# A sparse attention layer with a ternary FFN: units 3 and 4 rotated from PSUM, joined root powers, row-tile norms, and a new order of calls

## What was changed

Units 3 and 4 are no longer copied to SBUF by ScalarE: VectorE multiplies them with the tables straight from PSUM, and GpSimd adds and scales them. ScalarE scales units 0 and 1 and copies the past half of the second selection tile. The roots of units 8 to 10 and 11 to 13 are taken together. The bias row is split in four pieces; the query rows are loaded by the sync queue. ScalarE writes the residual into the output's bank in place of matmuls with the identity. Both LayerNorms run by row tile, each with its own power, the FFN's second layer is called by row tile, and the last rows are written by VectorE alone. The softcap buffer has three slots instead of two. All lists of calls are reordered.

```diff
-DIRECT = 3
-ROTATED_DVE = {0, 1, 2, 8, 9, 10, 11, 12, 13}
+DIRECT = 5
+ROTATED_DVE = {0, 1, 2, 3, 4, 8, 9, 10, 11, 12, 13}
 SUM_DVE = {0, 1}
-SCALED_COPY = {3, 4, 5, 6}
+SCALED_COPY = {5, 6}
 
 LATE_SCALES = {0: 7, 7: 13}
-SCALE_DVE = {0, 1, *LATE_SCALES.values()}
+SCALE_DVE = set(LATE_SCALES.values())
...
+CAPPED_SLOTS = 3
...
-            row_trig()
             first_up_weights()
             x_half(0)
             x_half(1)
+            row_trig()
+            causal()
             key_trig()
+            queries()
+            wq_rest(1)
             identity()
-            wq_rest(1)
-            causal()
+            off_diagonal()
             up_weights()
             wq_rest(2)
+            wq_rest(3)
+            wq_rest(4)
+            out_weights()
             gate_weights()
-            out_weights()
-            wq_rest(4)
-            wq_rest(3)
-            off_diagonal()
             distance()
+            ffn_weights()
             residual_rows()
-            ffn_weights()
...
-                    if i == 3:
-                        pe.wait_ge(bias_lo, 1)
+                    pe.wait_ge(bias_lo, piece)
...
-                pe.wait_ge(copied, j + 1)
+                pe.wait_ge(terms[3 + j], 3)
...
-                    pe.wait_ge(bias_lo, 2)
-
-                    pe.wait_ge(copied, NU - DIRECT)
+                    pe.wait_ge(layer_bias_lo, 1)
+
+                    pe.wait_ge(res_placed, 1)
                     mm(o_ps.rearrange("p (j d) -> p j d", j=NQT), onesr[:],
-                       brow[:, 0:DIM].unsqueeze(1).broadcast_to([P, NQT, DIM]), True, False)
+                       brow[:, 0:DIM].unsqueeze(1).broadcast_to([P, NQT, DIM]), False, False)
                 pe.wait_ge(yg_done, s + 1)
                 for j in range(NQT):
                     m = mm(o_ps[:, DIM * j:DIM * (j + 1)], yg[:, s % 2, P * j:P * (j + 1)], wo[:, s, :], False, s == HEADS - 1)
                 m.then_inc(out_mm, 1)
-
-            def residual():
-
-                pe.wait_ge(res_in, 16)
-                for j in range(NQT):
-                    mm(o_ps[:, DIM * j:DIM * (j + 1)], ident, res[:, j, :], False, False)
...
-            def second_layer(g):
+            def second_layer(g, j):
 
                 pe.wait_ge(hlo_done, g + 1)
-                for j in range(NQT):
-                    for part in range(2):
-                        m = mm(f_ps[j], hr[:, g % HSLOTS, part, P * j:P * (j + 1)], w2q[:, g, :], False, g == NF - 1)
-                    m.then_inc(f2_mm, 1)
+                for part in range(2):
+                    m = mm(f_ps[j], hr[:, g % HSLOTS, part, P * j:P * (j + 1)], w2q[:, g, :], False, part == 1 and g == NF - 1)
+                m.then_inc(f2_mm[j], 1)
...
+            latent(0)
             warm_up(6)
-            latent(0)
             latent(1)
             warm_up(6)
             project_keys(0)
             project_keys(1)
             project_first()
             project(3)
+            turn(0)
             project(4)
-            turn(0)
+            values_of(0)
+            turn(1)
+            turn(2)
             project_keys(5)
-            turn(1)
-            project(6)
-            turn(2)
             selection_scores(0)
             selection_scores(1)
+            project(6)
+            turn(3)
+            scores(0)
+            values_of(1)
             project(7)
-            values_of(0)
-            turn(3)
             project_keys(8)
-            scores(0)
+            turn(4)
+            values_of(2)
             project(9)
             project(10)
-            turn(4)
             project_keys(11)
-            values_of(1)
-            scores(1)
-            turn(5)
-            values_of(2)
+            values_of(3)
             project(12, 0)
             project(12, 1)
-            values_of(3)
-            scores(2)
+            turn(5)
             project(13)
             turn_mask(0)
             turn_mask(1)
-            scores(3)
+            scores(1)
             turn(6)
+            scores(2)
             values(0)
             values(1)
             turn(7)
             turn_y(0)
...
             gate(13)
-            turn_y(14)
             output(11)
             output(12)
             gate(14)
             turn_y(15)
-            layer_bias(0)
             output(13)
             gate(15)
-            residual()
             output(14)
             output(15)
             tail_bridge(12)
+            layer_bias(0)
             turn_x1()
+            second_residual(0)
             layer_bias(1)
-            second_residual(0)
             second_residual(1)
             first_layer(0, 0)
             first_layer(1, 0)
             first_layer(0, 1)
-            first_layer(2, 0)
             first_layer(1, 1)
             first_layer(3, 0)
+            first_layer(2, 0)
             first_layer(2, 1)
+            first_layer(3, 1)
             first_layer(4, 0)
-            first_layer(3, 1)
             first_layer(4, 1)
             first_layer(5, 0)
+            first_layer(6, 0)
             first_layer(5, 1)
-            first_layer(6, 0)
-            second_layer(0)
-            second_layer(1)
             first_layer(6, 1)
-            second_layer(2)
+            second_layer(0, 0)
+            second_layer(0, 1)
+            second_layer(1, 1)
+            second_layer(2, 1)
+            second_layer(1, 0)
+            second_layer(2, 0)
             first_layer(7, 0)
             first_layer(7, 1)
-            second_layer(3)
-            second_layer(4)
-            second_layer(5)
-            second_layer(6)
-            second_layer(7)
+            second_layer(3, 1)
+            second_layer(3, 0)
+            second_layer(4, 1)
+            second_layer(4, 0)
+            second_layer(5, 0)
+            second_layer(6, 0)
+            second_layer(7, 0)
+            second_layer(5, 1)
+            second_layer(6, 1)
+            second_layer(7, 1)
...
+            def scale_unit(i):
+
+                act.wait_ge(added[i], 1)
+                act.wait_ge(rstd_done, i + 1)
+                for n in range(unit_width(i)):
+                    o = qn[:, i % 2, HD * n:HD * (n + 1)]
+                    m = nc.scalar.activation(o, o, ACT.Identity, scale=rstd[:, i, n:n + 1])
+                m.then_inc(scaled[i], 1)
+
+            def past_selection():
+
+                act.wait_ge(sel_mm, 2)
+                w = P * STRIDE
+                nc.scalar.activation(work[:, SEL_AT[1]:SEL_AT[1] + w], ps[:, 1, 0:w], ACT.Copy).then_inc(sel_ready[1], 1)
...
+                    if s >= 2 * CAPPED_SLOTS:
+                        act.wait_ge(probs_done, s + 2 - 2 * CAPPED_SLOTS)
...
+            def place_residual():
+
+                act.wait_ge(res_in, 16)
+                act.wait_ge(copied, NU - DIRECT)
+                nc.scalar.activation(o_ps, res[:, :, :].rearrange("p j d -> p (j d)"), ACT.Copy).then_inc(res_placed, 1)
...
-            bias_high(True)
+            bias_high(0)
+            bias_high(1)
+            bias_high(2)
+            halve_gate_bias()
+            layer_bias_high()
+            bias_high(3)
             store_latent()
             measure(0)
             measure(1)
             measure(2)
+            scale_unit(0)
             measure(3)
+            scale_unit(1)
+            store_unit(0)
             measure(4)
-            store_unit(0)
+            store_unit(1)
+            store_unit(2)
+            store_values(0)
+            past_selection()
             measure(5)
-            store_unit(1)
-            copy_unit(3)
-            store_unit(2)
-            copy_unit(4)
             measure(6)
             copy_unit(5)
+            store_values(1)
+            copy_unit(6)
             measure(7)
-            store_values(0)
-            copy_unit(6)
+            measure(8)
             copy_unit(7)
-            measure(8)
-            halve_gate_bias()
             copy_unit(8)
...
-                    nc.vector.tensor_copy(work[:, at:at + w * j], ps[:, j, 0:w * j]).then_inc(sel_ready[j], 1)
+                    dve.wait_ge(sel_ready[j], 1)
...
+            def rows_in(n, j):
+                return f_ps[j] if n else r1[:, j, :]
+
+            def statistics(n, j):
+
+                if n:
+                    dve.wait_ge(f2_mm[j], NF)
+                else:
                     dve.wait_ge(out_mm, HEADS)
-                statistics(0, r1[:, j, :], j, st1_link)
-
-            def first_rows(j):
-                normalised(0, r1[:, j, :], j, x1[:, j, :], x1_done[j])
-
-            def first_half_out():
-                normalised(1, f_ps[0], 0, y[:, 0, :], y_done[0])
+                nc.vector.bn_stats(stats[:, n, j, :], rows_in(n, j)).then_inc(rows_measured[n][j], 1)
+
+            def deviation(n, j):
+
+                dve.wait_ge(rows_measured[n][j], 1)
+                nc.vector.bn_aggr(mv[:, n, j, :], stats[:, n, j, :]).then_inc(rows_joined[n][j], 1)
+                dve.wait_ge(rows_joined[n][j], 1)
```

(218 more changed lines are left out.)

276 lines of the change are left out of this document (125 added, 151 removed).

## The computation

```python
def _rmsnorm(x, w):
    return x * jax.lax.rsqrt(jnp.mean(x * x, axis=-1, keepdims=True) + EPS) * w
...
def _forward(x, w_q, b_q, w_down, b_down, w_up, b_up, w_o, b_o, qn_w, kn_w, gate_w, gate_b):
    q = (x @ w_q + b_q).reshape(b, t, HEADS, HEAD_DIM)      # 16 heads of 128
    kv = (x @ w_down + b_down) @ w_up + b_up                # latent of 64, 4 key/value heads
    ...
    q = _apply_rotary(_rmsnorm(q, qn_w), emb)
    k = _apply_rotary(_rmsnorm(k, kn_w), emb)
    ...
    s = jnp.einsum('bhqd,bhkd->bhqk', qs, ks) / math.sqrt(SEL_DIM)   # head 0, first 64 numbers
    s = jnp.where(tri, -jnp.inf, s)
    idx = jax.lax.top_k(s, SEL_TOPK)[1]                     # 64 keys of each query, for all heads
    ...
    scores = jnp.einsum('bhqd,bhkd->bhqk', q, k) / math.sqrt(HEAD_DIM)
    scores = jnp.tanh(scores / SOFTCAP) * SOFTCAP
    scores = scores + _alibi_bias(HEADS, t)[None] + amask
    y = jnp.einsum('bhqk,bhkd->bhqd', jax.nn.softmax(scores, axis=-1), v)
    gate = jax.nn.sigmoid(jnp.einsum('bhtd,hde->bhte', y, gate_w) + gate_b[None, :, None, :])
    y = (y * gate).transpose(0, 2, 1, 3).reshape(b, t, HEADS * HEAD_DIM)
    return y @ w_o + b_o
...
x = _layernorm(x + attention(x))                            # x: (4, 512, 256)
x = _layernorm(x + gelu(x @ ternary(w1).T + b1) @ ternary(w2).T + b2)
```

## The kernel as it stood

| what | value |
|---|---|
| time, median of 3 runs | 134.45 us (134.4 to 134.72) |
| the profiled execution's own time | 134.49 us |
| its span, slowest core (all cores) | 132.4 us (130.4 to 132.4) |
| TensorE matmul busy (weight loads) | 122.7 us, 93% (101.9 us, 77%) |
| VectorE, ScalarE, GpSimd busy | 91.0, 76.8, 69.5 us |
| VectorE busy, 30 to 50 us | 19.7 of 20 us |
| TensorE weight loads busy, 30 to 50 us | 12.9 of 20 us |
| TensorE matmul and weight loads busy, 60 to 110 us | 50.0 and 47.0 of 50 us |
| granted TensorE clock | 1.00 up to 125 us, 0.81 after |

### One profiled run, no edit

How to read it: one execution, slowest core, us unless ns; L and a number is a source line. 1 busy time by engine, 2 the same in 40 slices (tenths; PEclk the granted TensorE clock), 3 DMA queues, 4 the chain that set the end, 5 groups by cost and what they waited for, 6 DMA issues and landing times.

```text
span 132.4 us, 2338 instructions; the slowest of 8 cores (130.4 to 132.4 us)
## 1 busy us (share of the span) xinstructions
PE 122.7 (93%) x739; PEld 101.9 (77%) x739; DVE 91.0 (69%) x230; ACT 76.8 (58%) x226; POOL 69.5 (53%) x77
## 2 busy tenths in 40 slices
PE   6999999899999995969999999999999999999940
PEld 6893867348485665949999999999998997889940
DVE  2060084199999999899959897797859572246951
ACT  0550437969869919855779966756563533516501
POOL 7069586899998989998971444440450000020020
PEclk9999999999999999999999999999999999999995
DMA  4899999970000009800000000000000000000002
GB/s 62 190 265 252 385 309 312 314 240 6 0 0 2 0 5 309 322 2 0 2 5 0 0 0 2 5 0 0 0 0 0 5 0 0 0 0 5 0 0 79
DMA packets 3629, 10.20 MB, mean 77 GB/s; under 512 B 929, under 2 KB 1761, under 8 KB 3106
## 3 DMA queue, kind: packets, MB, share of 16 engines
q1 hardware_dynamic: 2896, 9.64, 23.8%
q10 hardware_dynamic: 722, 0.42, 1.3%
HBM read 9.79 MB, written 0.26 MB: 76 GB/s over the span
## 4 chain that ended last, share of the span: by engine, by line
PE 43%; POOL 10%; issue 10%; DVE 1%; POOLq 1%; ACT 0%
PE psum L557 39%; POOL rstd L1653 4%; PE psum L758 3%; POOL rotated L459 2%; PE psum L671 2%; POOL rotated L467 1%; POOL mean_squares L1651 1%; POOL rotation_terms L447 1%; DVE bn_stats L1418 1%; POOLq L140 1%; POOL ln_rstd L1680 1%; ACT rotation_terms L1129 0%; DVE mean_var L1409 0%; DVE ln_var L1411 0%; DVE ln_shift L1454 0%
## 5 line engine op out<-in xcount | busy, mean ns | idle before, releaser
L557 PE MATMUL psum<-V_and_twos,probs 128*128 128x129 f32 x192 | 23.8, 275 | 1.4 <-ACT probs L1049 1.4
L557 PEld LDWEIGHTS psum<-V_and_twos,probs 128*128 128x128 f32 x192 | 23.1, 192 | 2.0 <-ACT probs L1049 1.6
L459 POOL TENSOR_TENSOR rotated<-rotation_terms 128x512 f32<-128x512 f32 (+2 forms) x12 | 15.0, 1250 | 9.1 <-DVE rotation_terms L433 5.3
L1680 POOL TENSOR_TENSOR ln_rstd<-ln_var,minus_half 128x2 f32<-128x2 f32 x2 | 1.4, 711 | 29.5 <-DVE ln_var L1411 29.5
L995 ACT ACTIVATE squares<-psum 128x128 bf16<-128x128 f32 x48 | 12.8, 297 | 5.6 <-PE psum L557 5.6
L557 PE MATMUL psum<-w_o,y_gated 128*128 128x256 f32 x64 | 15.9, 379 | 0.0
L557 PE MATMUL psum<-x_queries_T_and_w_q 128*128 128x512 f32 (+2 forms) x40 | 15.8, 518 | 0.0
L1351 DVE SCALAR_TENSOR_TENSOR softcapped<-distance,softcapped 128x640 f32<-128x640 f32 x16 | 14.1, 898 | 1.3 <-ACT softcapped L1040 1.1
L1653 POOL TENSOR_TENSOR rstd<-mean_squares,minus_half 128x4 f32<-128x4 f32 (+2 forms) x14 | 14.2, 1017 | 1.2
L557 PE MATMUL psum<-qT_hi_lo,kT_hi_lo 128*128 128x512 f32 (+3 forms) x72 | 12.9, 327 | 0.0
L1049 ACT ACTIVATE probs<-softcapped 128x640 f32<-128x640 f32 x16 | 11.8, 737 | 1.3 <-DVE softcapped L1351 1.3
(11 more groups left out here) (113 smaller groups left out, 256.1 us busy)
## 6 DMA issues: line engine op xcount, KB each, us to landing
w_o<-in_w_o SPq DMA_DIRECT2D x1, 2048.0 KB, 14.8
x_queries_T_and_w_q<-in_w SPq DMA_DIRECT2D x2, 1024.0 KB, 8.5
x_queries_T_and_w_q<-in_x_wq SPq DMA_DIRECT2D x3, 512.0 KB, 15.5
gate_w<-in_gate_w SPq DMA_DIRECT2D x1, 1024.0 KB, 8.3
x_keys_T_and_w_down<-in_x_down SPq DMA_DIRECT2D x2, 288.0 KB, 4.7
x_queries_T_and_w_q<-in_x_wq ACTq DMA_DIRECT2D x1, 384.0 KB, 8.8
x_queries_T_and_w_q<-in_x_wq SPq DMA_DIRECT2D x1, 384.0 KB, 9.1
distance<-in_dist SPq DMA_DIRECT2D x1, 320.0 KB, 17.5
```

The source lines that it names most:

```text
L459: ops.tensor_tensor(s, rot[:, i % 2, 0, 0:HD * n], rot[:, i % 2, 1, 0:HD * n], ALU.add).then_inc(added[i], 1)
L557: return pe.matmul(o, lhsT, rhs, start=start, stop=stop, skip_group_check=True)
L1680: nc.gpsimd.tensor_tensor(lnr[:, n, :], lnv[:, n, :], mhalf[:, 0:NQT], ALU.pow).then_inc(lnr_done, 1)
```

## Forecast, written ahead of the run

Bound by one chain up to 51 us and by TensorE from 60 to 110; 3 us (values earlier) + 1 (residual) + 0.7 (end), less about 0.4 for frictions, gave 4.3 us gained: 130.2 us, range 127.8 to 132.6.

## Timing with the edit

Faster: a run takes 3.0% less time than it did.

The changed kernel takes 130.4 us (median of 4 runs, 130.29 to 131.51) against 134.58 us before (4 runs); the ratio is 0.9702, 95% interval 0.9642 to 0.9762. The change is faster by 4.2 us. Where a kernel had an execution in which one die ran longer at a lower clock, the times and ratios in this document leave that execution out.

What follows compares the result with a forecast made beforehand.

Steps and rivals of the forecast that it cites:

- the start of the selection: VectorE taking the first selection scores: earlier through unit 2 readied early, less six added multiplications, only 1 us of gain kept.
- the way from it to the values: Selection scores to first values: 0.7 us lower part, 0.68 us scaling and 0.41 us copy moved, alternation saving perhaps 0.4 us.
- the residual: On TensorE in the dense stretch: removing the residual's matmuls was to save 1.0 us.
- The values start about 3 us earlier: Chain from selection scores to the values on TensorE: all gains ahead of the values together, about 3 us.
- the order of VectorE's 32 steps, the copy and the scaling: VectorE's selection: alternating the two tiles saves perhaps 0.4 us, the copy moves 0.41 us to ScalarE, the scaling leaves, 0.68 us.
- Why the selection started late: Before the first scores: VectorE idle 4.79 us because unit 2 was scaled only at 23.09, then queued behind a projection.
- GpSimd keeps up: GpSimd loses rotation products and four late root pairs (about 1.2 us each), more than its added scalings, so should keep up.
- Minus 1.3, plus 1.3, minus 1.0 on TensorE: Dense stretch: less a 1.3 us wait, plus 1.3 us for one head's scores, minus the residual's 1.0 us.
- The tail: At the end: one tile's statistics, aggregation and the shift leave the path, about 0.7 us; the power may shrink a little.
- 0.4 of frictions: Subtracted from the summed gains: about 0.4 us for frictions in the new order.
- The forecast way to a slower kernel: Units 3 and 4 push selection to 27 us, then busy VectorE holds the heads back: 135.5 us; chance of slower 0.07.

## Review

### Why the prediction was right, and which of its steps were off

Predicted 130.2 us (127.8 to 132.6), measured 130.4. The main cause is the one forecast: TensorE starts on the values 3.4 us earlier (47.89 instead of 51.26 us on a late core, one where the keys' projection starts at about 15 us), and the stretch behind it does not shrink or grow with that start. With unit 2 rotated and turned (transposed) late again, in the otherwise changed kernel, the first values came 2.1 us later and the time rose by 2.2 us, to 132.6. That the sum came within 0.2 us is in part luck: the start of the selection gained more than forecast, the way from it to the values and the residual less, and these misses cancelled.

- **"The values start about 3 us earlier": right, 3.4.** Its parts were sized differently. The start of the selection gained 1.64 us where 1 was kept; the way from the scores to the values gained 1.63 where 2.2 was summed. With the order of VectorE's 32 steps, the copy and the scaling put back, 0.6 us was lost, not the 1.5 that the prediction had for these three (0.4, 0.41 and 0.68). TensorE does the scores of two heads just ahead of the first values and hides part of any gain in front: from the first bias to the first values 2.01 us pass after the change, 1.63 before it.
- **Why the selection started late: half right.** The prediction put VectorE's 4.79 us of idle time down to unit 2 and the projection ahead of its turn, and counted the products of units 3 and 4 only as a cost. In the kernel before unit 2 did come last (stored at 25.34, with the first bank free at 24.75). But unit 2 early, done alone in that kernel, gave 135.3 us and first scores no earlier (11.02 us after the keys' projection, 10.81 before): ScalarE's copies of units 3 and 4 held the two banks that the scores are written to until 25.4 and 26.6 us, and the scores still stood behind the projection of unit 6, up to 25.7. The change removes all three: it readies unit 2 early, frees the banks by rotating units 3 and 4 from PSUM, and calls the scores ahead of that projection. What each of the last two is worth by itself no run shows; in the otherwise changed kernel, unit 2 late and turned behind that projection cost 2.50 us at the first scores.
- **GpSimd keeps up: right.** The 1.31 us that TensorE waited for GpSimd before the turn of unit 8 are gone.
- **"Minus 1.3, plus 1.3, minus 1.0 on TensorE": wrong in the last term.** That is the wait for GpSimd gone, one head's scores moved behind the first values, and the residual's matmuls removed. The stretch from the first values to the last output matmul shrank by 0.53 us (64.08 to 63.55, medians of eight cores; by 0.31 on the slowest). The residual's matmuls were taken for work on a full engine by their 1.03 us; they stood where TensorE would wait for the last head's gate anyway, and put back they cost 0.47 us.
- **The tail: right in sum, with its parts mixed.** Predicted were 0.7 us won and 0.4 of frictions; from the last output matmul to the end 0.37 us was won. From the last aggregation to the last write's issue the change wins 0.63 us (2.23 to 1.60), and between the transposes of the first norm's output and the last aggregation it gives back 0.31 (9.96 to 10.27). With the second norm and the second layer's call order put back the time was 131.76 us, 0.9 us more on this stretch, of which some 0.5 is a slower landing of the last write that stays unexplained.
- **The load order was left out.** With the old one under the new lists the kernel took 131.5 us, 0.7 us slower by the ratios, which is not clear of the noise. In its trace one early core stood for 1.4 us without query rows, its granted clock fell to 0.50, and it ended last. In the kernel before, such starving is seen too: core 5, with its latent rows written at 10.35 us, waits 1.3 us for query rows, runs at 0.50 from 16 to 18 us, and ends at 131.4 us, hardly before a late core that had them at 14.04 (132.4). In ten of fifteen further executions of that kernel the slowest core had a mean granted clock of 0.965 to 0.969, as the starved one here (0.968), and ended 0.1 to 0.4 us behind the next. So with the old order such a core can end behind the late ones, by little.
- **The forecast way to a slower kernel** (the products of units 3 and 4 push the selection to 27 us) did not come: the scores were there at 24.38.

After the change the first scores come 9.17 to 9.18 us after the keys' projection on all eight cores, and that projection starts at 10.95 to 11.65 us on five of them and at 14.1 to 15.2 on three. In both profiled executions the slowest core is a late one. The key rows do not land later there; TensorE works at half its rate for longer, as the last section shows. Why it does so on some cores stays open, and no run here moved it.

### What to carry to other kernels

When a chain is started late, list everything its first instruction needs, the banks it writes to and the work ahead of it on its own engine as well as its operands: one of the three freed alone gained nothing here, all together 1.6 us. Take the gain of work removed from a full engine by what stood behind it; if that waits for another engine, only the rest is won. In a program on eight cores compare the stages core by core: here the slowest one was at times a starved core before the change and a late one after it, and the early cores gained 6.5 us (median) where the late ones gained 4.

### What the runs showed of the hardware

TensorE starts at half its rate, and for how long differs from core to core. After the change, core 4 (late) and then core 0 (early), the same instructions:

```profile
7.63 1.97 PE L569 MATMUL psum<-x_keys_T_and_w_down 128*64 128x512 f32 x2
9.53 2.93 PE L569 MATMUL psum<-ones_square 128*128 128x128 f32 x12
```

```profile
5.97 1.07 PE L569 MATMUL psum<-x_keys_T_and_w_down 128*64 128x512 f32 x2
6.97 1.60 PE L569 MATMUL psum<-ones_square 128*128 128x128 f32 x12
```

From 4 to 12 us TensorE is busy all the time on both, with 28 matmuls on core 4 and 53 on core 0, while the column of the granted clock reads 1.00 on both. The warm-up matmuls start 0.21 us apart at first and 0.11 later, a weight load takes 0.33 us and then 0.19, and the switch comes at 13.8 us on core 4, at 4.1 on core 0. The key rows landed 4.2 to 5.7 us after their issue on core 4, 4.2 to 5.4 on core 0, and TensorE waited for them on neither. In the eight profiled executions, 64 cores, the 33 with the switch at 10.6 us or later start the keys' projection after 13.8 us, and the 30 with it at 7.8 or earlier before 11.8; one core slowed down a second time, from 7.6 to 11.6 us, and lies between (12.99). This is what makes a core late; what sets the moment of the switch no run shows.

One short wait early in the program was followed by a loss larger than its length: after 1.41 us without query rows the granted clock was 0.50 from 16 to 22 us on that core, and its first scores came 5 us later behind the keys' projection than on a core that never waited (14.12 against 9.17 us).

VectorE's small mask steps take up to 3.6 times their usual length beside GpSimd. On core 4 after the change, two equal instructions of 128x256 take 0.42 and 1.50 us, and the second ends 0.28 us behind GpSimd's addition:

```profile
42.28 1.83 DVE L1370 TENSOR_TENSOR not_selected<-not_selected,constants 128x256 bf16<-128x256 bf16 x2
42.44 1.39 POOL L467 TENSOR_TENSOR rotated<-rotation_terms 128x512 f32<-128x512 f32 x1
```

The tile view of the same core gives the spread:

```profile
L1370 DVE TENSOR_TENSOR not_selected<-not_selected,constants x2: 419/960/1500, 42.3 to 42.6; 128x256 bf16<-128x256 bf16 x2
```

Before, both took 0.41 us and the two comparisons ahead of them were long instead, 0.80 and 1.09 us against 0.63 and 0.43; the second of them, too, ended 0.28 us behind an addition by GpSimd. With the lower part of unit 5 (0.68 us) moved out of the way, the stretch from the last step to the distances shrank by only 0.08 us, from 2.81 to 2.73: most of that gain was lost here. The Trainium skill, "GPSIMD Engine Reference", section "Specifications", says that GpSimd shares its SBUF interfaces with VectorE and contends with instructions that have two SBUF inputs; by that rule, the rows agree for the second multiplication, at 1.1 us for one instruction, while the first, which overlaps the addition for 0.26 us, took its usual 0.42. The comparisons have one SBUF input each and lengthened as well; whether they fall under the page's other case, a 2-port performance mode, no run here shows.
